# Weight splitting moved out of the first FFN pass into the attention passes, with four weight slots instead of two

## The edit

Four things are done together.

1. `wb` has four slots, with a semaphore each (`W0` to `W3`); block n goes to slot n % 4. The PSUM buffers stay two.
2. The 96 blocks of FFN weights are no longer split at their first use. In each of the attention passes 2 to 7, a new function `presplit` splits 16 of them through a buffer of its own, `spl`, of two slots, and saves them to the scratch.
3. All FFN passes, the first one too, load the ready pairs (`False` in place of `f == 0`).
4. The first down product of an expert pair waits for each of its eight inputs in turn, not for all eight before it starts.

```diff
-        wb = ...sbuf_tensor("wb", [128, 2 * 2048], BF16)
+        wb = ...sbuf_tensor("wb", [128, 4 * 2048], BF16)
+        spl, _ = take16(128, 2 * 2048)
...
         def load_w(buf, sl, wsem, fp32_src, scratch_blk, first, reuse_tok):
             if first:
-                W("sync", t_wsf_prev[sl])
+                fs = sl % 2
+                W("sync", t_wsf_prev[fs])
...
+        def presplit(fp32_src, scratch_blk, pi):
+            fs = pi % 2
+            W("sync", t_wsf_prev[fs])
+            dfi = bd.do("sync", lambda E, fs=fs, src=fp32_src:
+                        E.dma_start(out=wsf[:, 1024 * fs:1024 * fs + 1024],
+                                    in_=src), "F%d" % fs, 16)
+            W("scalar", dfi, t_spl_scrw[fs])
+            thi = bd.do("scalar", lambda E, fs=fs:
+                        E.copy(spl[:, 2048 * fs:2048 * fs + 1024],
+                               wsf[:, 1024 * fs:1024 * fs + 1024]), "S", 1)
+            W("vector", thi)
+            tlo = bd.do("vector", lambda E, fs=fs:
+                        E.tensor_sub(spl[:, 2048 * fs + 1024:2048 * fs + 2048],
+                                     wsf[:, 1024 * fs:1024 * fs + 1024],
+                                     spl[:, 2048 * fs:2048 * fs + 1024]), "V", 1)
+            t_wsf_prev[fs] = tlo
+            W("gpsimd", tlo)
+            t_spl_scrw[fs] = bd.do("gpsimd", lambda E, fs=fs, dst=scratch_blk:
+                                   E.dma_start(out=dst,
+                                               in_=spl[:, 2048 * fs:2048 * fs + 2048]),
+                                   "SW%d" % fs, 16)
...
             for oc in range(16):
-                sl = oc % 2
+                sl = oc % 4
...
             if a + 1 < NA:
                 last["xnf"] = bd.tok("T")
                 t_xnf_next = att_prep_tr(lns_next)
+
+            if a >= 2:
+                for pi, (srcw, dstw) in enumerate(
+                        presplit_jobs[16 * (a - 2):16 * (a - 1)]):
+                    presplit(srcw, dstw, pi)
 
             for tt in range(2):
...
-                                     f == 0, t_wb_prev[sl])
+                                     False, t_wb_prev[sl])
...
-                    W("tensor", dwd, last["pmm%d" % sl])
-                    if oc == 0:
-                        W("tensor", *t_r2)
+                    W("tensor", dwd, last["pmm%d" % (sl % 2)])
                     mmd = None
                     for ch in range(8):
+                        if oc == 0:
+                            W("tensor", t_r2[ch])
```

More of the change, by code:

```diff
@@ L106, in build_nc @@
         gate_sb = _st.enter_context(nc.sbuf_tensor("gate_sb", [128, 64], F32))
-        wb = _st.enter_context(nc.sbuf_tensor("wb", [128, 2 * 2048], BF16))
+        wb = _st.enter_context(nc.sbuf_tensor("wb", [128, 4 * 2048], BF16))
         wbig = _st.enter_context(nc.sbuf_tensor("wbig", [128, 2 * 2048], BF16))
@@ L115, in build_nc @@
         rzb = _st.enter_context(nc.sbuf_tensor("rzb", [128, 4], F32))
-        ARF = 27648
+        ARF = 28288
         AR = _st.enter_context(nc.sbuf_tensor("AR", [128, ARF], F32))
@@ L169, in build_nc @@
         p7 = _st.enter_context(nc.psum_tensor("p7", [128, 512], F32))
-        semnames = ["I", "X", "W0", "W1", "WV0", "WV1", "B0", "B1",
+        semnames = ["I", "X", "W0", "W1", "W2", "W3", "WV0", "WV1", "B0", "B1",
                     "SH", "PV", "PV2", "O0", "O1", "F0", "F1", "SW0", "SW1",
@@ L202, in build_nc @@
         }
-        t_wb_prev = [None, None]
+        t_wb_prev = [None] * 4
         t_wv_prev = [None, None]
@@ L208, in build_nc @@
         t_wb_scrw = [None, None]
+        t_spl_scrw = [None, None]
         def load_w(buf, sl, wsem, fp32_src, scratch_blk, first, reuse_tok):
             if first:
-                W("sync", t_wsf_prev[sl])
[L213 to L217, removed]
+                fs = sl % 2
[3 more added lines that the diff above has]
+                                        in_=src), "F%d" % fs, 16)
+                W("scalar", dfi, t_wb_scrw[fs], reuse_tok)
+                thi = bd.do("scalar", lambda E, fs=fs, sl=sl, b=buf:
                             E.copy(b[:, 2048 * sl:2048 * sl + 1024],
-                                   wsf[:, 1024 * sl:1024 * sl + 1024]), "S", 1)
+                                   wsf[:, 1024 * fs:1024 * fs + 1024]), "S", 1)
                 W("vector", thi)
-                tlo = bd.do("vector", lambda E, sl=sl, b=buf:
+                tlo = bd.do("vector", lambda E, fs=fs, sl=sl, b=buf:
                             E.tensor_sub(b[:, 2048 * sl + 1024:2048 * sl + 2048],
-                                         wsf[:, 1024 * sl:1024 * sl + 1024],
+                                         wsf[:, 1024 * fs:1024 * fs + 1024],
                                          b[:, 2048 * sl:2048 * sl + 1024]), "V", 1)
-                t_wsf_prev[sl] = tlo
+                t_wsf_prev[fs] = tlo
                 W("gpsimd", tlo)
@@ L228, in load_w @@
                             E.dma_start(out=dst, in_=b[:, 2048 * sl:2048 * sl + 2048]),
-                            "SW%d" % sl, 16)
-                t_wb_scrw[sl] = tsw
+                            "SW%d" % (sl % 2), 16)
+                t_wb_scrw[fs] = tsw
                 return tlo
@@ L336, in att_prep_tr @@
             return t_xnf
+        presplit_jobs = []
+        for ic in range(16):
+            presplit_jobs.append((wsup[ic], ssup[ic]))
+        for e in range(8):
+            for ic in range(4):
+                presplit_jobs.append((wup[e, ic], sup_s[e, ic]))
+        for oc in range(8):
+            for ep in range(4):
+                presplit_jobs.append((wdown[oc, ep], sdn_s[oc, ep]))
+        for oc in range(8):
+            for ih in range(2):
+                presplit_jobs.append((wsdown[oc, ih], ssdn[oc, ih]))
+        assert len(presplit_jobs) == 96
         lns0 = att_prep_ln(0)
@@ L394, in build_nc @@
             for oc in range(16):
-                sl = oc % 2
+                sl = oc % 4
                 dw = load_w(wb, sl, "W%d" % sl, wqk[oc], sqk[oc], a == 0,
                             t_wb_prev[sl])
-                W("tensor", dw, t_xnf, last["pmm%d" % sl])
+                W("tensor", dw, t_xnf, last["pmm%d" % (sl % 2)])
                 mm = None
                 for kc in range(KC):
-                    mm = mm_triple(pmm[sl][:, 0:TA],
+                    mm = mm_triple(pmm[sl % 2][:, 0:TA],
                                    wsl(wb, sl, kc), wsl(wb, sl, kc, True),
@@ L420, in build_nc @@
                                       [0:64, :, 2 * c, :],
-                                   pmm[sl][0:64, 0:TA].rearrange("p (t2 t) -> p t2 t", t2=2),
+                                   pmm[sl % 2][0:64, 0:TA].rearrange("p (t2 t) -> p t2 t", t2=2),
                                    0.125), "V", 1)
@@ L426, in build_nc @@
                                         [64:128, :, c, :],
-                                   pmm[sl][64:128, 0:TA].rearrange("p (t2 t) -> p t2 t", t2=2),
+                                   pmm[sl % 2][64:128, 0:TA].rearrange("p (t2 t) -> p t2 t", t2=2),
                                    0.125), "V", 1)
@@ L432, in build_nc @@
                                          [0:64, :, 2 * c, :],
-                                      pmm[sl][0:64, 0:TA].rearrange("p (t2 t) -> p t2 t", t2=2)),
+                                      pmm[sl % 2][0:64, 0:TA].rearrange("p (t2 t) -> p t2 t", t2=2)),
                                "S", 1)
@@ L437, in build_nc @@
                                            [64:128, :, c, :],
-                                      pmm[sl][64:128, 0:TA].rearrange("p (t2 t) -> p t2 t", t2=2)),
+                                      pmm[sl % 2][64:128, 0:TA].rearrange("p (t2 t) -> p t2 t", t2=2)),
                                "S", 1)
-                last["pmm%d" % sl] = e2
+                last["pmm%d" % (sl % 2)] = e2
                 t_evac_qk = e2
@@ L533, in build_nc @@
             for oc in range(8):
-                sl = oc % 2
+                sl = oc % 4
                 dwp = load_w(wb, sl, "W%d" % sl, wproj[oc], sproj[oc], a == 0,
                              t_wb_prev[sl])
-                W("tensor", dwp, t_omq_ev if oc == 0 else None, last["pmm%d" % sl])
+                W("tensor", dwp, t_omq_ev if oc == 0 else None, last["pmm%d" % (sl % 2)])
                 mmp = None
                 for m in range(8):
-                    mmp = mm_triple(pmm[sl][:, 0:TA],
+                    mmp = mm_triple(pmm[sl % 2][:, 0:TA],
                                     wsl(wb, sl, m), wsl(wb, sl, m, True),
@@ L551, in build_nc @@
                                    [:, :, 16 * a:16 * a + 16],
-                                pmm[sl][:, 0:TA].rearrange("p (h g) -> p h g", h=16),
+                                pmm[sl % 2][:, 0:TA].rearrange("p (h g) -> p h g", h=16),
                                 bproj_sb[:, oc:oc + 1], None, ALU.add), "V", 1)
-                last["pmm%d" % sl] = tpe
```

(43 more changed lines are left out.)

## The computation

```python
xn = layernorm(x)                                    # (2, 8192, 1024)
q, k, v = split(xn @ w_qkv.T)                        # 16 heads of 64
attn = softmax(einsum('bnhd,bngd->bnhg', q, k) / 8)
o = einsum('bnhg,bngd->bnhd', attn, v)
att = swapaxes(o, 1, 2).reshape(b, n, d) @ w_proj.T + b_proj
h = einsum('th,eih->tei', xn, up)                    # 8 experts, 512 wide
routed = einsum('tei,ehi,te->th', relu(h)**2, down, cw)   # cw: top 2, grouped
shared = relu(xn @ shared_up.T)**2 @ shared_down.T   # 2048 wide
out = x + att + routed + shared
```

## Where the time went without the edit

| what | value |
|---|---|
| timed runs | median 4877.25 us of 2 (4813.68 and 4940.82) |
| the profiled execution's own time | 4668.95 us |
| its span, slowest core | 4667.3 us (all cores 4641.2 to 4667.3) |
| mean granted TensorE clock | 0.84 on both dies |
| PE busy / DVE / ACT / POOL | 74% / 22% / 12% / 4% |
| chain that ended last | PE 67%, DVE 9%, DMA 8%, issue 7%, ACT 5% |
| first attention pass, the seven others, first FFN pass begin about | 0, 341, 1700 us |
| PE idle before the first down product (L853), all passes | 49.2 us in 12 waits |
| pass a = 3: last ACT copy of the x transposes ends, first exp starts | 810.3, 817.9 us |
| pass a = 3: products with exp, then projection | 816 to 863, 864 to 896 us |
| 24 matmuls of 256 columns in a row, fastest / slow | 2.8 / 4.5 us |

### One profiled run, no edit

The page is one execution under the profiler, slowest core; times in us unless marked ns, Lnnn a source line. Parts: engine busy times, 40 slices in busy tenths (PEclk is TensorE's granted clock), DMA queues, the critical chain, the costliest instruction groups (busy, mean ns, idle before and its releaser), DMA issues.

```text
span 4667.3 us, 46964 instructions; the slowest of 8 cores (4641.2 to 4667.3 us)
## 1 busy us (share of the span) xinstructions
PE 3468.7 (74%) x16592; PEld 1831.7 (39%) x16592; DVE 1027.6 (22%) x2190; ACT 576.5 (12%) x1190; POOL 165.8 (4%) x292
## 2 busy tenths in 40 slices
PE   4666676766767746666666667999969999799996
PEld 2445464554645622222222233434424433344442
DVE  2111111111111142222222233222231222312222
ACT  1111011010110111111111111110110111110010
POOL 1000000000000000000000000000000000000000
PEclk8677778778787768788788779999969999799997
DMA  5333425324253223233233232222223222222222
GB/s 147 117 117 91 118 90 137 93 79 133 81 130 101 84 88 99 90 108 100 81 102 98 87 122 78 91 82 92 88 91 105 81 86 90 86 95 90 91 88 84
DMA packets 144465, 456.53 MB, mean 98 GB/s; under 512 B 34520, under 2 KB 34648, under 8 KB 144224
## 3 DMA queue, kind: packets, MB, share of 16 engines
q1 hardware_dynamic: 99696, 361.16, 24.8%
q0 software_dynamic: 27136, 88.16, 5.7%
q10 hardware_dynamic: 17408, 4.20, 1.0%
HBM read 361.11 MB, written 75.50 MB: 94 GB/s over the span
## 4 chain that ended last, share of the span: by engine, by line
PE 67%; DVE 9%; DMA 8%; issue 7%; ACT 5%; ACTq 2%; DVEq 0%; SPq 0%; POOL 0%; POOLq 0%
PE p L253 58%; PE p L482 3%; PE p L464 3%; DMA wb<-sqk 3%; ACTq L379 2%; DMA AR<-sv 2%; DVE wb L222 2%; DMA wb<-sproj 2%; ACT wb L218 1%; DMA AR<-AR 1%; DVE wbig L222 1%; PE p L902 1%; DVE AR L836 1%; DVE AR L844 1%; ACT AR L475 1%
## 5 line engine op out<-in xcount | busy, mean ns | idle before, releaser
L253 PE MATMUL p<-AR,wb 128*128 128x256 bf16 (+1 forms) x9216 | 1756.4, 357 | 631.7 <-DVE wb L222 339.1
L253 PEld LDWEIGHTS p<-AR,wb 128*128 128x128 bf16 x9216 | 960.3, 106 | 1436.0 <-issue 902.9
L253 PE MATMUL p<-AR,wbig 128*128 128x512 bf16 x4608 | 1077.7, 398 | 201.9 <-DVE wbig L222 106.3
L253 PEld LDWEIGHTS p<-AR,wbig 128*128 128x128 bf16 x4608 | 463.9, 102 | 815.7 <-issue 330.2
L841 ACT ACTIVATE AR<-AR 128x512 f32<-128x512 f32 x128 | 80.6, 630 | 1303.2 <-DVE AR L836 1303.2
L877 DVE TENSOR_TENSOR AR<-p,AR 128x512 f32<-128x512 f32 x128 | 88.5, 692 | 685.0 <-PE p L253 665.8
L253 PE MATMUL p<-AR 128*128 128x512 bf16 x768 | 186.1, 398 | 57.1 <-DMA AR<-sv 41.3
L836 DVE TENSOR_SCALAR AR<-p 128x512 f32<-128x512 f32 x128 | 88.5, 691 | 516.9 <-PE p L253 516.9
L482 PE MATMUL p<-AR 128*128 128x65 f32 x512 | 124.2, 421 | 78.8 <-ACT AR L475 78.8
L482 PEld LDWEIGHTS p<-AR 128*128 128x128 f32 x512 | 114.0, 328 | 95.7 <-issue 95.7
L464 PE MATMUL p<-AR 72*128 72x128 f32 x512 | 130.6, 416 | 18.0 <-DMA AR<-AR 17.9
(11 more groups left out here) (88 smaller groups left out, 1256.7 us busy)
## 6 DMA issues: line engine op xcount, KB each, us to landing
wb<-sqk SPq DMA_DIRECT2D x112, 512.0 KB, 4.1
wb<-sup_s SPq DMA_DIRECT2D x96, 512.0 KB, 3.5
wbig<-sdn_s SPq DMA_DIRECT2D x96, 512.0 KB, 3.5
AR<-sv SPq DMA_DIRECT2D x56, 512.0 KB, 4.0
wb<-sproj SPq DMA_DIRECT2D x56, 512.0 KB, 3.3
wb<-ssup SPq DMA_DIRECT2D x48, 512.0 KB, 3.4
wbig<-ssdn SPq DMA_DIRECT2D x48, 512.0 KB, 3.6
AR<-x_res SPq DMA_DIRECT2D x32, 512.0 KB, 5.5
```

What stands on the lines that cost most here:

```text
L253: E.matmul(psum_ap, wa, xa_, start=(first_flag and i == 0), stop=(stop_flag and i == 2)),
```

## Timing with the edit

The kernel now needs 6.1% less time.

| | before | after |
|---|---|---|
| median of the timed runs | 4836.66 us (10 runs, 4672.08 to 4955.02) | 4465.07 us (11 runs, 4379.21 to 4706.7) |
| ratio, 95% interval | | 0.9387 (0.9349 to 0.9425) |
| profiled execution, its span | 4668.95, 4667.3 us | 4384.18, 4382.6 us |
| evacuation of the last projection block (DVE) starts at | 1640.5 us | 1927.3 us |
| attention passes 2 to 6, mean from one v evacuation to the next | 190.0 us | 242.5 us |

The kernel is 6.1% faster. The profiled executions differ by 284.7 us of span: the attention part became 286.8 us longer (1927.3 - 1640.5), and the rest 571.5 us shorter (3026.8 to 2455.3).

A forecast was written before the change was run, and what follows sets the result against it. It took TensorE in the first FFN pass to be bound by splitting, queued behind VectorE's evacuation. -400 - 100 - 60 + 325 = -235 us, 5% of the profiled 4669 us; 5% off the timed 4877 gives 4632, stated as 4600 us, range 4420 to 4780.

The forecast's parts named there:

- -400 us for the first FFN pass: First FFN pass: loading ready pairs takes it from 1040 us down to the later passes' 640 us, about -400 us.
- -100 us for the waits on weight loads in the attention: Attention passes: four weight slots remove TensorE's waits for weight loads, 65 + 35 us, about -100 us.
- -60 us for waiting input by input: 16 first down products: waiting for each input in turn hides the 4.1 us before each, about -60 us.
- +325 us for the dry stretch ahead of the exp: Six attention passes: 16 splits ahead of the first exp take some 62 us, 8 hidden, 54 exposed each, +325 us.
- The way to a slower kernel: Attention: colliding transfers make splits 6.1 us (+540 us), projection blocks run at 4.5 us (+80 us): about 4940 us; slower 0.11.

## Afterwards

### Why the prediction was right

It forecast 4600 us in the range 4420 to 4780, with -235 us on the profiled execution; the time was 4465.07 us and the profiled execution lost 284.8 us. The direction and all four mechanisms held. The sizes were off: measured one by one, the three gains together came to 661 us where 560 were forecast, and the price to 378 where 325 were, so part of the nearness of the sum is luck. The step from the profile to the timed runs, +4.5%, was too large: the median lay 1.8% above the profiled execution (4465.07 against 4384.18).

The main cause of the gain: in the first FFN pass of the kernel before, the split of each weight block stood behind the work on the block before in the lists of two engines. For a block of the down products the subtraction stood in VectorE's list behind the evacuation, so VectorE idled 7.5 us while TensorE multiplied and TensorE idled 2.3 us while VectorE split. For a block of the up products ScalarE's copy stood behind two of its steps as well, and TensorE idled 4.8 us. Loading ready pairs took that pass from 1117.0 to 605.0 us. It is the order and not the work: with the 96 splits left in that pass but put one place earlier, ahead of the evacuation, the pass took 670.6 us and the kernel 4233.5 us, against 4384.18 us for the change itself. Four weight slots alone left the pass at 1111.7 us.

- "-400 us for the first FFN pass" was too small. The splits moved, with nothing else of the change, shortened the pass by 486.9 us (1117.0 to 630.1). The term was read from a window of 1040 us, 1700 to 2740, laid on the round numbers of a first look; the pass reached from 1640.5 to 2757.5 us, and its head and tail, 77 us, were left out. A pass is measured from a mark in it to the same mark in the next. The prediction named VectorE's list alone; the larger part of the waits (252.6 us before up products, 106.3 us before down products) stood behind ScalarE's list too.
- "-100 us for the waits on weight loads in the attention" was a little large. Four slots alone made the attention part 81.6 us shorter. The waits for q and k weights fell from 65.2 to 4.8 us and those for the projection from 34.5 us to nothing in the list, but the wait for the evacuation of the k blocks rose from 7.2 to 37.0 us.
- "-60 us for waiting input by input" was about right on the waits, and short on what hangs on them. With the splits moved, two weight slots and the old wait, the four FFN passes took 2548.0 us from the end of the attention to the end, in the changed kernel 2455.3. Four slots have no part in this 92.7 us that shows: alone they left the FFN part at 3034.5 us where it had been 3026.8. Of the 92.7 us, 65.6 us were the 16 waits of 4.1 us, and 25.6 us came off TensorE's busy time (2228.6 to 2203.1 us for as many matmuls). A row of the kernel before shows why, below.
- "+325 us for the dry stretch ahead of the exp" had the right cause and was a little small. The wait for the exp grew from 78.8 to 456.8 us over the execution, +378 us or 63 us in each of six passes, not 54. The run of 16 splits took 67.2 us in the mean and not 62: the round of a buffer was about 9.3 us instead of 8.5. In the longest run the store landed in a median of 6.4 us and not in the 5.6 us of the first attention pass; in the other five the medians were 5.5 to 6.1 us, so the store explains a part of the longer round, and the rest is open. Nor did 8 us of the run overlap: in five of the six passes the score products that the exp needs were done about 3 us after the first copy started. With four buffers in place of two the wait fell to 311.5 us and the kernel took 4242.23 us; with the same splits spread behind the q, k and exp steps it was 78.1 us and the kernel took 4115.34 us.
- The way to a slower kernel did not come about. It had two steps: a split taking 6.1 us, where it took 4.7 (half of 9.3), and the projection running at 4.5 us a block behind each dry stretch. In the changed kernel the projection blocks behind the stretch of pass 3 were evacuated 2.6 us apart, at a granted clock of 0.93. Between the dry stretch and the projection lie 47 us of products. These ran at a granted clock of 0.50, but so they did in the kernel before, with the same steps of 5.0 us, and its projection had 0.92.

The sum: attention +286.8 us (the splits moved alone +379.9, the slots alone -81.6, together +298; the 11 us between are open), FFN -571.5 us (the splits moved alone -478.8, the rest -92.7), -284.7 us.

The Trainium skill, page "TensorE: Matmul & The Clock Gate", Part 1, says that "the default state is throttled, and activity releases the throttle". The trace agrees in two stretches of the changed kernel: the granted clock was 0.50 in the dry stretch and 0.97 in 2100 to 2400 us, where the FFN products follow each other (1.2 and 2.4 GHz are its two levels). In the 47 us of products behind the dry stretch, in which TensorE was busy for 33.7 us, it stayed at 0.50.

The Trainium skill, page "DMA: Bandwidth & Descriptors", section "Anatomy of one DMA — SWDGE (gpsimd) path", has a fit of 2.0 us plus the bytes at 436 GB/s; an estimate by it is 3.2 us for a store of 512 KB. The fastest such store of the changed kernel landed in 2.9 us, but the median in the dry stretch was 6.4 us, with fetches under way beside it, so the measurement decides.

### What to carry to other kernels

Before moving work out of a slow stage, see whether the engine that does it is idle while the one that waits is busy, and the reverse: then suspect the place of a step in an in-order list, and try putting the step one block ahead. In this kernel that alone gave 435 us (4668.95 to 4233.50), more than the whole change, and a block of moved work put in one piece ahead of something that another engine waits for made the same fault again. Nor was moving the work the cheap cure: put one place earlier, the splits left their pass 41 us longer than one without; spread over the attention passes, they left the attention part 105 us longer than four slots without splits did (1663.8 against 1558.9). The earlier place together with four slots was not run. Where a run of steps went through two buffers here, its pace was the round trip of a buffer with the store's landing under load, not the busy time of any engine. Time a stage from a mark to the same mark in the next stage, not by a window of round numbers.

### What was not expected

A wait cost more than its length here, since the matmuls behind it ran slower. The windows of the kernel before around one wait of 4.1 us (stretch, length, PE, PEld, DVE, ACT, POOL busy, granted clock, DMA share, GB/s):

```profile
3033.00:3039.00 6.00, 6.00 (x30) 2.70 (x29) 2.26 (x4) 1.51 (x3) 0.00 (x0) 1.00 0.53 211
3039.00:3045.00 6.00, 2.09 (x10) 0.77 (x8) 2.72 (x4) 1.60 (x3) 0.00 (x0) 0.87 0.01 1
3045.00:3050.00 5.00, 4.81 (x12) 1.81 (x13) 0.04 (x1) 0.00 (x0) 0.00 (x0) 0.50 0.02 3
3050.00:3056.00 6.00, 6.00 (x29) 2.67 (x27) 0.69 (x1) 0.00 (x0) 0.00 (x0) 0.97 0.23 74
```

In the 5 us behind the wait TensorE made 12 matmuls at a granted clock of 0.50; in the 6 us after that 29, at 0.97. Over the 16 such waits the removal gave 92.7 us for 65.6 us of waiting: 5.8 us for a wait of 4.1. In the first FFN pass of the kernel before the same shows in the rows (columns as above):

```profile
1641.00:2757.00 1116.00, 697.09 (x2485) 272.63 (x2485) 283.12 (x465) 173.46 (x273) 51.09 (x96) 0.79 0.29 94
```

TensorE was busy for 697 us there, at a granted clock of 0.79. From 1816 to 1873 us, where a wait of 2.29 us stood between one down product block and the next (24 matmuls each), the blocks took 5.34 and 7.03 us by turns; in the pass behind it, 180 such matmuls in a row took 39.0 us, 5.2 us a block.

With the splits moved and nothing else changed TensorE was busy for 551 us in that pass, at 0.93, with the same number of matmuls. Of the 487 us that moving them took off the pass some 146 us are therefore matmuls that had run slower, beside 359 us of waits for the subtractions. Together that is 18 us too many: new waits came in, the longest one of 21.8 us for an evacuation.
